# Operand planes cut block by block, x turned by VectorE and loaded ahead, MLP outputs side by side in one PSUM bank

## The chip, the cores and the metric

The kernel runs on one core of one Trainium2 chip. The metric is the device time of one execution in microseconds; the profile is of one execution of its own, whose time stands beside its span below.

## What is computed

A recommendation tower for 1024 samples. 39 embedding rows of 32 numbers are looked up for each sample and stacked to `e` (1024, 39, 32). A compressed interaction network of two layers works on it, each of them

```
def _cin_layer(h0, h, W):
    F0, Fi = (h0.shape[1], h.shape[1])
    K = W.shape[1]
    Wr = W.reshape(F0, Fi, K)
    return jnp.einsum('bid,bjd,ijk->bkd', h0, h, Wr)
conv1 = _cin_layer(x, x, W1)          # W1 (39*39, 128)
hidden1 = conv1[:, :half, :]          # half = 64
final1 = conv1[:, half:, :]
conv2 = _cin_layer(x, hidden1, W2)    # W2 (39*64, 128)
z = jnp.sum(jnp.concatenate([final1, conv2], axis=1), axis=2)
```

and a small MLP finishes: `h = [z, dense_ctx]` (208), `relu(h @ W_top1 + b_top1)` (512), `relu(. @ W_top2 + b_top2)` (256), `. @ W_top3` (1). All is float32.

## The kernel before

**Groups.** The batch goes through in NK = 32 groups of G = 32 samples. The semaphores order everything; each engine has one program written out by hand, a loop over the groups k.

**GpSimd (L154 to L163)** gathers the embedding rows of group k with ten indirect DMAs of 128 rows each into `gath` (4 buffers). It waits for nothing but the buffer of four groups ago.

**SyncE (L165 to L189)** writes the gathered rows to a DRAM tensor `xs_d` as a table of 39 rows (one for each field) by COLS = 1024 values (32 samples by 32 dimensions), 4 KB a row, and the first rows once more behind them so that a field index may run past 39 (`write_rows`, four DMAs: L149 twice, L150, L152). Then it loads the table back five times, as five *planes* of 117 partitions by 1024 values (L183, 468 KB each): plane n holds on its partitions the fields f + first + step * block, for 39 values of f and 3 of block, with (first, step) from `SHIFTS`. The order in the queue for group k is: wait until the rows of k are written; planes 0, 1, 2 of k; wait for the gather of k+1 and write its rows; planes 3 and 4 of k. `op` has NO = 2 buffers, so the planes of k also wait for the products of k-2.

**VectorE (L191 to L230)** forms seven products of two planes each (`PRODUCTS`, in two halves: 14 instructions a group, L210, tile `z`). The first needs planes 0, 1 and 2, the fourth plane 3, the seventh plane 4. A product buffer is free once TensorE has used it for the group before (`s_main`).

**TensorE (L359 to L495)** sums weights times products into `bank_H` (`main`, 7 steps a group), which is the hidden layer of the group. One group later it transposes it (`transpose_hidden`, L369, into `bank_T`), multiplies it and x with x (`gram`, into `bank_G`), and every four groups (a chunk) it does conv2, final1 and the MLP out of the two banks `bank_C` (`behind(k)`). For `gram` it also transposes x of each group (`transpose_x`, L377, into `bank_X`), out of `xh`, which ScalarE's queue loads from `xs_d` (L255).

**ScalarE (L232 to L357)** empties PSUM: per group the hidden layer (`h_sb`), its transpose (`hx`), x out of `bank_X` into `hx` and into the block-diagonal `xblk` (`place_x`, 2 + 8 copies), and the results of `gram` into `pq` and `gq` (`copy_pg`). `load_x(k+1)` stands behind `place_x(k)`. Where `finished` and `copied` stand, the MLP steps take turns in the two banks, each step waiting for the copy of the step but one before.

The lines that decide how a plane is fetched are L172 (`bass.AP(tensor, offset, [[step, count], ...])`, slowest dimension first) and the destination, all 117 partitions of `op`:

```
return bass.AP(xs_d.tensor, (k * XROWS + first) * COLS, [[COLS, F], [step * COLS, BLOCKS], [1, COLS]])
sp.dma_start(op[:, k % NO, n, :], plane(k, first, step)).then_inc(s_op[k % NO][n], 16)
```

Of the kernel before, what the change touches and what calls it, by code (L numbers as in the profile page):

```python
def build(nc, ctxT, ids, base, table, w1a, w1b, ident, w2, w1fa, w1fb, wt1c, wt1f, bt1, wt2, bt2, wt3, out):
# [10 lines left out]
    P = 128  # L12
# [23 lines left out]
    XH = 2 * F  # L36
# [5 lines left out]
    TURN = max(first + (BLOCKS - 1) * step for first, step in SHIFTS)  # L42
    XROWS = F + TURN + 5

# [18 lines left out]
    with ExitStack() as ctx:  # L63
# [26 lines left out]
        xh = sb("xh", [XH, NO, HALF])  # L90
        z = sb("z", [ROWS, NP, COLS])
        h_sb = sb("h_sb", [P, HALF])
        hx = sb("hx", [P, 2, TILES, HXW])
# [13 lines left out]
        bank_X = pb("bank_X")  # L107
# [16 lines left out]
        s_xh = [sem(f"s_xh{n}") for n in range(NO)]  # L124
# [13 lines left out]
        block = ctx.enter_context(nc.Block())  # L138

# [25 lines left out]
        @block.sync  # L165
        def _(sp):
            sp.dma_start(ids_sb[:, :, :], ids).then_inc(s_ids, 16)
            sp.dma_start(base_sb[:, :], base).then_inc(s_ids, 16)

            def plane(k, first, step):  # L170

                return bass.AP(xs_d.tensor, (k * XROWS + first) * COLS, [[COLS, F], [step * COLS, BLOCKS], [1, COLS]])  # L172

            for k in range(NK):
                if k == 0:
                    write_rows(sp, 0)
# [3 lines left out]
                for n, (first, step) in enumerate(SHIFTS):  # L180
                    if n == 3 and 0 < k < NK - 1:
                        write_rows(sp, k + 1)
                    sp.dma_start(op[:, k % NO, n, :], plane(k, first, step)).then_inc(s_op[k % NO][n], 16)  # L183
                if k == 0:
                    write_rows(sp, 1)

            sp.wait_ge(s_fc, NM * NCH)
            sp.dma_start(out.rearrange("b o -> o b"), y_sb).then_inc(s_out, 16)
            sp.wait_ge(s_out, 16)  # L189

        @block.vector  # L191
        def _(dve):
# [5 lines left out]
            nc.vector.memset(xblk[:, :, :, :, :], 0.0).then_inc(s_clear, 1)  # L198
            nc.vector.memset(gq[:, :, :], 0.0)
            nc.vector.memset(pq[HID:P, IHI:ILO, :], 0.0).then_inc(s_clear, 1)  # L200

            for k in range(NK):
                for n, (a, b) in enumerate(PRODUCTS):
                    for i in FRESH[n]:
                        dve.wait_ge(s_op[k % NO][i], 16 * (k // NO + 1))
                    if k > 0:
                        dve.wait_ge(s_main, NP * (k - 1) + n + 1)
                    for h in range(2):
                        cols = slice(h * HALF, (h + 1) * HALF)
                        nc.vector.tensor_tensor(z[:, n, cols], op[:, k % NO, a, cols], op[:, k % NO, b, cols],  # L210
                                                ALU.mult).then_inc(s_z, 1)
                if k == 2:
# [6 lines left out]
            nc.vector.tensor_copy(h_sb[:, :], bank_H[k % 2][:, :]).then_inc(s_h, 1)  # L219
# [13 lines left out]
        def _(act):  # L233
# [16 lines left out]

            def load_x(k):
# [3 lines left out]
                act.dma_start(xh[:, k % NO, :], xs_d[k, 0:F, :].rearrange("f (h c) -> f h c", h=2)).then_inc(s_xh[k % NO], 16)  # L255

            def copy_hidden(k):
# [3 lines left out]
                copy(h_sb[:, :], bank_H[k % 2][:, :]).then_inc(s_h, 1)  # L261
# [8 lines left out]
            def place_x(k):  # L270
# [5 lines left out]
                src = bank_X[:, 0:TH * XH].rearrange("p (t f h) -> p t f h", t=TH, h=2)  # L276
                for h in range(2):
                    tiles = slice(h * TH, (h + 1) * TH)
                    copy(hx[:, k % 2, tiles, HID:HXW], src[:, :, :, h])
                    for g in range(G4):  # L280
                        part = slice(g * D, (g + 1) * D)
                        last = copy(xblk[part, k % 2, tiles, g, :], src[part, :, :, h])
                last.then_inc(s_xc, 1)

            def copy_pg(k):
                for j, (t0, t1) in enumerate(FILLS):
                    act.wait_ge(s_pg, NF * k + j + 1)
                    if k == 0 and j == 0:
                        act.wait_ge(s_clear, 2)
# [12 lines left out]
            def finished(c, n):  # L302
                act.wait_ge(s_fin, NM * c + n + 1)
                return bank_C[(NM * c + n) % 2]
# [36 lines left out]

            load_x(0)
            for k in range(NK + 1):
# [3 lines left out]
                if k < NK:  # L347
                    place_x(k)
                    if k + 1 < NK:
                        load_x(k + 1)  # L350
                else:
# [8 lines left out]
        def _(pe):  # L360
# [11 lines left out]
            def transpose_x(k):  # L372
                pe.wait_ge(s_xh[k % NO], 16 * (k // NO + 1))
                if k > 0:
                    pe.wait_ge(s_xc, k)
                for t in range(TH):
                    last = nc.tensor.transpose(bank_X[:, t * XH:(t + 1) * XH], xh[:, k % NO, t * P:(t + 1) * P], ident_f[0:XH, 0:XH])  # L377
                last.then_inc(s_xt, 1)

            def gram(k, j):  # L380
# [8 lines left out]
                for n, t in enumerate(range(t0, t1)):  # L389
                    last = matmul(bank_G[(NF * k + j) % 2][0:HXW, n * G4 * F:(n + 1) * G4 * F], hx[:, k % 2, t, :],  # L390
# [3 lines left out]
            def main(k, products):  # L394
                for n in products:
                    if n == 0 and k >= 2:
                        pe.wait_ge(s_h, k - 1)
                    pe.wait_ge(s_z, 2 * (NP * k + n + 1))
                    for h in range(2):
                        last = matmul(bank_H[k % 2][64 * h:64 * h + HID, :], w1s[:, n, :], z[:, n, h * HALF:(h + 1) * HALF],  # L400
# [3 lines left out]
            def copied(c, n):  # L404
                if NM * c + n > 0:
                    pe.wait_ge(s_fc, NM * c + n)
                return bank_C[(NM * c + n + 1) % 2]

            def conv2(c):
# [3 lines left out]
                bank = copied(c, -1)  # L413
                pe.wait_ge(s_pgc, NF * CHUNK * (c + 1))
                for f in range(ILO):
                    last = matmul(bank[0:K2, 0:CW], w2f[:, f, :], pq[:, f, at:at + CW], f == 0, f == ILO - 1)
                last.then_inc(s_fin, 1)

            def final1(c):
# [5 lines left out]
                bank = copied(c, 0)  # L425
                for f in range(THIRD):
                    for h in range(2):
                        last = matmul(bank[64 * h:64 * h + FIN1, 0:CW // 2], w1f[:, f, :],
# [3 lines left out]
            def mlp1(c):  # L432
                _, col = in_chunk(c)
                if c == 0:
                    pe.wait_ge(s_mlp, 16 * 7)
                for m in range(MC1):
                    cols = slice(m * P, (m + 1) * P)
                    if m == 0:
                        copied(c, 2)
                    bank = copied(c, 1 + m)  # L440
                    matmul(bank[:, 0:CW], wt1c_sb[:, cols], c2_sb[:, :], True, False)
                    matmul(bank[:, 0:CW], wt1f_sb[:, cols], f1_sb[:, col:col + CW], False, True).then_inc(s_fin, 1)

            def mlp2(c):
                for m in range(MC2):
                    bank = copied(c, 1 + MC1 + m)
                    for kc in range(MC1):
                        if m == 0:
                            copied(c, 3 + kc)
                        last = matmul(bank[:, 0:CW], wt2_sb[:, kc, m * P:(m + 1) * P], r1[:, kc, :], kc == 0, kc == MC1 - 1)  # L450
                    last.then_inc(s_fin, 1)

            def mlp3(c):
                bank = copied(c, 1 + MC1 + MC2)
                for kc in range(MC2):
                    copied(c, 3 + MC1 + kc)
                    last = matmul(bank[0:1, 0:CW], wt3_sb[:, kc:kc + 1], r2[:, kc, :], kc == 0, kc == MC2 - 1)
# [16 lines left out]
            for k in range(NK + 1):  # L474
# [6 lines left out]
                if k < NK:  # L481
                    transpose_x(k)
# [17 lines left out]
SHIFTS = [(0, 0), (3, 6), (4, 3), (17, 2), (0, 8)]  # L500
# [10 lines left out]
def pair_rows(fields):  # L511

    seen, direct, swapped = set(), [], []
    for a, b in PRODUCTS:
        for f in range(fields):
            for block in range(BLOCKS):
                p, q = ((f + first + step * block) % fields for first, step in (SHIFTS[a], SHIFTS[b]))
                new = (p, q) not in seen
                seen.update([(p, q), (q, p)])
# [74 lines left out]
```

## Time and profile before

| | |
|---|---|
| time, median of 3 runs | 476.08 us (475.7 to 476.29) |
| the profiled execution, own time | 475.04 us |
| its span, first to last instruction | 473.2 us |
| mean granted clock of TensorE | 0.982 of full |
| PE busy | 410.1 us (87%) |
| POOL busy | 312.3 us (66%) |
| DVE busy | 295.1 us (62%) |
| ACT busy | 285.7 us (60%) |
| HBM traffic | 90.76 MB read, 8.39 MB written |

PE is TensorE, POOL GpSimd, DVE VectorE, ACT ScalarE, SP SyncE; SPq and ACTq are DMA issues by those sequencers. Time between two gathers in which GpSimd's sequencer prepares the next is not in POOL's busy time but stands as "issue". The share of a DMA queue is the time that its packets took, over 16 DMA engines times the span.

### The profile page before, as it was taken

What the parts mean: (1) busy time and instruction counts of PE and PEld (TensorE: products, weight loads), DVE (VectorE), ACT (ScalarE), POOL (GpSimd) and SP (SyncE); (2) the same over time, 40 slices, a digit from 0 to 9 for tenths busy, and PEclk for the clock granted to TensorE, in tenths of its full rate; (3) what the DMA queues carried; (4) which work ended last, traced back from release to release, by engine and by line L of the source; (5) the groups of instructions that cost most, each with busy time, mean ns of one, the idle gap of its engine ahead of it and who ended that gap; (6) DMA issues with size and microseconds to landing.
All of it is one profiled execution on the core that took longest, in us unless ns stands there. A gap on an engine that the chain in (4) does not pass through costs nothing.

```text
span 473.2 us, 7913 instructions
## 1 busy us (share of the span) xinstructions
PE 410.1 (87%) x2688; PEld 229.4 (48%) x2688; DVE 295.1 (62%) x465; ACT 285.7 (60%) x934; POOL 312.3 (66%) x324
## 2 busy tenths in 40 slices
PE   0007598779998999999999999999999999999987
PEld 0002233235554565556555465556555655556576
DVE  3416578658567776765666667777776566668430
ACT  0012077576576747776777647774777677764752
POOL 4777777777777777777777777777777777700000
PEclk9999599898999999999999999999999999999999
DMA  8585687778887888878788888888887888887000
GB/s 226 131 210 160 185 268 242 202 219 253 211 247 230 273 208 217 270 221 232 210 245 230 231 224 253 236 249 220 240 241 209 224 246 240 235 248 239 3 1 0
DMA packets 43934, 99.69 MB, mean 211 GB/s; under 512 B 9803, under 2 KB 21973, under 8 KB 43766
## 3 DMA queue, kind: packets, MB, share of 16 engines
q1 hardware_dynamic: 29090, 85.25, 59.9%
q0 software_dynamic: 10240, 5.26, 8.2%
q10 hardware_dynamic: 4564, 8.68, 6.9%
q8 instruction: 21, 0.34, 0.3%
q14 instruction: 19, 0.16, 0.1%
HBM read 90.76 MB, written 8.39 MB: 210 GB/s over the span
## 4 chain that ended last, share of the span: by engine, by line
POOL 62%; issue 20%; PE 9%; DMA 5%; ACT 2%; DVE 1%; SPq 1%; DVEq 0%
POOL gath L161 62%; PE bank_C L362 4%; PE bank_H L362 3%; DMA op<-xs_d 2%; DMA gath<-in_table,ids_sb 2%; PE bank_G L362 1%; DMA xs_d<-gath 1%; DMA base_sb<-in_base 1%; DVE z L210 1%; ACT pq L249 1%; ACT gq L249 1%; PE bank_T L369 0%; ACT xblk L249 0%; SPq L183 0%; DVE gq L229 0%
## 5 line engine op out<-in xcount | busy, mean ns | idle before, releaser
L161 POOL DMA_INDIRECT gath<-in_table,ids_sb x320 | 312.1, 975 | 102.2 <-issue 97.2
L210 DVE TENSOR_TENSOR z<-op 117x512 f32<-117x512 f32 x448 | 280.7, 697 | 143.7 <-DMA op<-xs_d 136.8
L362 PE MATMUL bank_H<-z,w1s 117*64 117x512 f32 x896 | 223.9, 624 | 52.0 <-DVE z L210 51.2
L362 PEld LDWEIGHTS bank_H<-z,w1s 117*64 117x64 f32 x896 | 56.5, 139 | 146.1 <-issue 97.3
L362 PEld LDWEIGHTS bank_G<-xblk,hx 128*103 128x103 f32 x512 | 67.3, 169 | 50.9 <-issue 26.8
L362 PE MATMUL bank_G<-xblk,hx 128*103 128x156 f32 x512 | 83.6, 307 | 0.4 <-DVE gq L229 0.4
L249 ACT ACTIVATE gq<-bank_G 39x156 f32<-39x156 f32 (+5 forms) x279 | 77.8, 279 | 3.2
L249 ACT ACTIVATE hx<-bank_T 128x512 f32<-128x512 f32 x31 | 18.7, 602 | 94.5 <-PE bank_T L369 94.5
L249 ACT ACTIVATE xblk<-bank_X 32x156 f32<-32x156 f32 x256 | 74.3, 290 | 2.2
L249 ACT ACTIVATE pq<-bank_G 64x240 f32<-64x240 f32 (+1 forms) x192 | 64.5, 336 | 4.3 <-PE bank_G L362 0.8
L362 PE MATMUL bank_C<-pq,w2f 128*128 128x128 f32 x320 | 37.7, 278 | 0.2 <-ACT pq L249 0.2
L362 PEld LDWEIGHTS bank_C<-pq,w2f 128*128 128x128 f32 x320 | 36.4, 192 | 1.9 <-issue 1.9
L249 ACT ACTIVATE hx<-bank_X 128x156 f32<-128x156 f32 x64 | 19.2, 299 | 16.5 <-PE bank_X L377 16.1
L369 PEld LDWEIGHTS bank_T<-ident_f,h_sb 128*128 128x128 f32 x128 | 13.8, 143 | 27.1 <-issue 27.1
L369 PE MATMUL bank_T<-ident_f,h_sb 128*128 128x128 f32 x128 | 21.3, 289 | 0.0
L362 PE MATMUL bank_C<-r,wt_sb 128*128 128x128 f32 (+1 forms) x160 | 20.6, 275 | 0.2
L362 PE MATMUL bank_C<-c_sb,wt1c_sb 128*128 128x128 f32 x64 | 13.3, 289 | 8.4 <-ACT r L319 7.9
L249 ACT ACTIVATE h_sb<-bank_H 128x512 f32<-128x512 f32 x31 | 18.4, 594 | 1.1 <-PE bank_H L362 0.8
L249 ACT ACTIVATE c_sb<-bank_C 128x128 f32<-128x128 f32 x8 | 2.2, 277 | 27.7 <-PE bank_C L362 27.7
L362 PEld LDWEIGHTS bank_C<-r,wt_sb 128*128 128x128 f32 (+1 forms) x160 | 17.0, 170 | 2.4 <-issue 1.3
L249 ACT ACT_TABLE_LOAD x1 | 1.3, 1283 | 23.9 <-DMA xs_d<-gath 23.9
L362 PEld LDWEIGHTS bank_C<-c_sb,wt1c_sb 128*128 128x128 f32 x64 | 9.8, 190 | 10.1 <-ACT r L319 9.4
(22 smaller groups left out, 112.0 us busy)
## 6 DMA issues: line engine op xcount, KB each, us to landing
op<-xs_d SPq DMA_DIRECT2D x160, 468.0 KB
gath<-in_table,ids_sb POOLq DMA_INDIRECT x320
xh<-xs_d ACTq DMA_DIRECT2D x32, 156.0 KB
xs_d<-gath SPq DMA_DIRECT2D x32, 140.0 KB
xs_d<-gath SPq DMA_DIRECT2D x32, 100.0 KB
w2f<-in_w ACTq DMA_DIRECT2D x1, 1280.0 KB, 10.4
wt_sb<-in_wt ACTq DMA_DIRECT2D x1, 512.0 KB, 12.2
xs_d<-gath SPq DMA_DIRECT2D x32, 15.0 KB
```

Of the source, the lines that this page charges most:

```text
L161: pool.indirect_dma_start(out=gath[:, k % NG, j, :], out_offset=None, in_=table, in_offset=bass.IndirectOffsetOnAxis(ap=ids_sb[:, k, j:j + ...
L210: nc.vector.tensor_tensor(z[:, n, cols], op[:, k % NO, a, cols], op[:, k % NO, b, cols], ALU.mult).then_inc(s_z, 1)
L249: return nc.scalar.activation(dst, src, ACT.Copy)
L362: return nc.tensor.matmul(dst, lhsT, rhs, start=first, stop=last)
L369: last = nc.tensor.transpose(bank_T[:, t * P:(t + 1) * P], h_sb[:, t * P:(t + 1) * P], ident_f[:, :])
```

## The change

Five edits come together.

1. **Planes.** In `plane` the two outer dimensions change places: block is now the slowest, field the next. The partitions of a plane follow (block * 39 + f instead of f * 3 + block), as do the host's weight rows. `SHIFTS` has other values and a third entry, the number of blocks: the fifth plane has 2 (78 partitions), the others 3. The products and `main` of the seventh pair use 78 rows (`KROWS`). The largest shift grows from 21 to 33, so `write_rows` repeats 112 lanes (140 KB) instead of 80 (100 KB).
2. **x by VectorE.** `transpose_x`, `bank_X` and `xh` are gone. ScalarE's queue loads x into `xg`, with the dimension on the partition side split so that two VectorE transposes of 32x32 blocks a group, at the end of the group's products, write x straight into `hx`. The load is five DMAs a group (one of 128 partitions, four of 7) in place of one.
3. **Earlier.** x of group k+2 is loaded in ScalarE's iteration k, behind `copy_pg(k-1)`, and `place_x(k)` (now 4 copies of 312 values out of `hx`) stands behind that.
4. **Sample order.** The host permutes the samples in a group; `h_sb` is written in another order, and `main` reads `z` with a stride.
5. **MLP banks.** `step_bank`: the four outputs of the first MLP layer stand side by side in one bank and are read when all four are done; in the last chunk some steps get banks of their own.

```
-            def plane(k, first, step):
+            def plane(k, first, step, blocks):
-                return bass.AP(xs_d.tensor, (k * XROWS + first) * COLS, [[COLS, F], [step * COLS, BLOCKS], [1, COLS]])
+                return bass.AP(xs_d.tensor, (k * XROWS + first) * COLS, [[step * COLS, blocks], [COLS, F], [1, COLS]])
...
-                    sp.dma_start(op[:, k % NO, n, :], plane(k, first, step)).then_inc(s_op[k % NO][n], 16)
+                    sp.dma_start(op[0:F * blocks, k % NO, n, :], plane(k, first, step, blocks)).then_inc(s_op[k % NO][n], 16)
...
-SHIFTS = [(0, 0), (3, 6), (4, 3), (17, 2), (0, 8)]
+SHIFTS = [(0, 0, 3), (1, 9, 3), (3, 15, 3), (16, 6, 3), (0, 7, 2)]
...
+                for b in range(2):
+                    last = nc.vector.transpose(hx[:, k % 2, :, HID + b * XB:HID + (b + 1) * XB],
+                                               xg[:, k % NO, b, :].rearrange("p (t c) -> p t c", c=XB))
+                last.then_inc(s_xt, 1)
...
+            def lanes_x(k):
+                return bass.AP(xs_d.tensor, k * XROWS * COLS, [[COLS // G4, G4], [COLS, XB], [1, COLS // G4]])
+            def more_x(k, g):
+                return xs_d[k, XB:F, g * (COLS // G4):(g + 1) * (COLS // G4)]
             def load_x(k):
                 act.wait_ge(s_x[k % NX], written(k))
                 if k >= NO:
                     act.wait_ge(s_xt, k - NO + 1)
-                act.dma_start(xh[:, k % NO, :], xs_d[k, 0:F, :].rearrange("f (h c) -> f h c", h=2)).then_inc(s_xh[k % NO], 16)
+                act.dma_start(xg[:, k % NO, 0, :], lanes_x(k)).then_inc(s_xg[k % NO], 16)
+                for g in range(G4):
+                    act.dma_start(xg[g * XB:g * XB + F - XB, k % NO, 1, :], more_x(k, g)).then_inc(s_xg[k % NO], 16)
...
                 if k > 0:
                     copy_pg(k - 1)
+                if k + 2 < NK:
+                    load_x(k + 2)
                 if k < NK:
+                    place_x(k)
                     behind(k)
```

Two places show the order. The first is SyncE's queue for group 1 and the start of group 2, before:

```order
L183 DMA op<-xs_d 117x1x1024 [waits s_x1]
L183 DMA op<-xs_d 117x1x1024 x2
L149 DMA xs_d<-gath 112x320 [waits s_gath2]
L149 DMA xs_d<-gath 12x320
L150 DMA xs_d<-gath 1x256
L152 DMA xs_d<-gath 80x320
L183 DMA op<-xs_d 117x1x1024 x2
L183 DMA op<-xs_d 117x1x1024 [waits s_z,s_x2]
```

and the same place in the changed kernel:

```order
L192 DMA op<-xs_d 117x1x1024 [waits s_x1]
L192 DMA op<-xs_d 117x1x1024 x2
L158 DMA xs_d<-gath 112x320 [waits s_gath2]
L158 DMA xs_d<-gath 12x320
L159 DMA xs_d<-gath 1x256
L161 DMA xs_d<-gath 112x320
L192 DMA op<-xs_d 117x1x1024
L192 DMA op<-xs_d 78x1x1024
L192 DMA op<-xs_d 117x1x1024 [waits s_z,s_x2]
```

The order is the same; the repeat has 112 lanes and the fifth plane 78 partitions. The rows give the SBUF side of a plane only; its DRAM side is the line in `plane` quoted above.

The second place is ScalarE from the last copies of `copy_pg` to the next hidden layer, before:

```order
L249 ACTIVATE gq<-bank_G 13x13x8
L249 ACTIVATE h_sb<-bank_H 128x512 [waits s_ht,s_main]
L249 ACTIVATE hx<-bank_T 128x4x2x64 [waits s_pg,s_ht]
L249 ACTIVATE hx<-bank_X 128x4x39 [waits s_pg,s_xt]
L249 ACTIVATE xblk<-bank_X 32x4x39 x4
L249 ACTIVATE hx<-bank_X 128x4x39
L249 ACTIVATE xblk<-bank_X 32x4x39 x4
L255 DMA xh<-xs_d 78x512 [waits s_xt,s_x0]
L249 ACTIVATE pq<-bank_G 64x20x12 [waits s_pg]
```

and in the changed kernel:

```order
L267 ACTIVATE gq<-bank_G 13x13x8
L281 DMA xg<-xs_d 128x1x256 [waits s_xt,s_x0]
L283 DMA xg<-xs_d 7x256 x4
L267 ACTIVATE xblk<-hx 32x8x39 [waits s_pg,s_xt]
L267 ACTIVATE xblk<-hx 32x8x39 x3
L267 ACTIVATE h_sb<-bank_H 128x4x4x32 [waits s_ht,s_main]
L267 ACTIVATE hx<-bank_T 128x4x2x64 [waits s_pg,s_ht]
L267 ACTIVATE pq<-bank_G 64x20x12 [waits s_pg]
```

The load and the placing of x moved from behind the transposed hidden layer to ahead of `h_sb`.

## Rows read from the trace of the kernel before

**Rows 1.** The page: busy time by engine, and the chain by line

```profile
PE 410.1 (87%) x2688; PEld 229.4 (48%) x2688; DVE 295.1 (62%) x465; ACT 285.7 (60%) x934; POOL 312.3 (66%) x324
POOL 62%; issue 20%; PE 9%; DMA 5%; ACT 2%; DVE 1%; SPq 1%; DVEq 0%
```

**Rows 2.** Costliest groups: busy us, mean ns, idle before and its releaser

```profile
L161 POOL DMA_INDIRECT gath<-in_table,ids_sb x320 | 312.1, 975 | 102.2 <-issue 97.2
L210 DVE TENSOR_TENSOR z<-op 117x512 f32<-117x512 f32 x448 | 280.7, 697 | 143.7 <-DMA op<-xs_d 136.8
```

**Rows 3.** ScalarE's copy of the hidden layer, four groups apart

```profile
362.83 0.60 ACT L249 ACTIVATE h_sb<-bank_H 128x512 f32<-128x512 f32 x1
...
413.67 0.60 ACT L249 ACTIVATE h_sb<-bank_H 128x512 f32<-128x512 f32 x1
```

**Rows 4.** The page: DMA packets, queues (q1 SyncE's, q0 GpSimd's, q10 ScalarE's)

```profile
DMA packets 43934, 99.69 MB, mean 211 GB/s; under 512 B 9803, under 2 KB 21973, under 8 KB 43766
...
q1 hardware_dynamic: 29090, 85.25, 59.9%
q0 software_dynamic: 10240, 5.26, 8.2%
q10 hardware_dynamic: 4564, 8.68, 6.9%
```

**Rows 5.** DMA from 428 to 432 us: only planes in flight

```profile
DMA packets 304, 1.14 MB, mean 285 GB/s; under 512 B 26, under 2 KB 26, under 8 KB 304
...
q1 hardware_dynamic: 304, 1.14, 80.6%
```

**Rows 6.** DMA from 160 to 164 us, q1 alone

```profile
q1 hardware_dynamic: 277, 0.98, 67.3%
```

**Rows 7.** Stretches: PE, PEld, DVE, ACT, POOL busy, clock, DMA share, GB/s

```profile
24.00:60.00 36.00, 17.36 (x60) 5.50 (x60) 16.18 (x26) 6.11 (x18) 27.17 (x29) 0.86 0.70 188
...
260.00:360.00 100.00, 97.44 (x653) 54.62 (x653) 69.50 (x111) 69.10 (x228) 76.22 (x79) 1.00 0.85 234
```

**Rows 8.** The chain from the gather of group 29 to its hidden layer

```profile
402.20 9.59 DMA op<-xs_d
...
417.45 0.27 PE bank_X L377 x4
```

**Rows 9.** First planes, first products

```profile
23.50 4.31 SPq L183 DMA_DIRECT2D op<-xs_d  x5
...
33.94 2.54 DVE L210 TENSOR_TENSOR z<-op 117x512 f32<-117x512 f32 x4 [16.29 <-DMA op<-xs_d]
```

**Rows 10.** Timeline of the end: last hidden layer, MLP steps, last gram and chunk

```profile
447.58 1.94 PE L362 MATMUL bank_H<-z,w1s 117*64 117x512 f32 x8
...
449.56 0.69 DVE L219 COPY h_sb<-bank_H 128x512 f32<-128x512 f32 x1 [6.58 <-PE bank_H L362]
...
452.23 0.49 PE L362 MATMUL bank_C<-c_sb,wt1c_sb 128*128 128x128 f32 x2 [1.12 <-ACT r L319]
...
455.45 1.75 PE L362 MATMUL bank_G<-xblk,hx 128*103 128x156 f32 x12
```

**Rows 11.** ScalarE and TensorE behind `copy_pg`, two kinds of groups

```profile
389.47 0.60 ACT L249 ACTIVATE h_sb<-bank_H 128x512 f32<-128x512 f32 x1
...
391.46 0.66 PE L369 MATMUL bank_T<-ident_f,h_sb 128*128 128x128 f32 x4
...
402.08 0.59 ACT L249 ACTIVATE h_sb<-bank_H 128x512 f32<-128x512 f32 x1
...
404.43 0.66 PE L369 MATMUL bank_T<-ident_f,h_sb 128*128 128x128 f32 x4
```

**Rows 12.** ScalarE's issue of x, and its copies by shape

```profile
407.07 0.31 ACTq L255 DMA_DIRECT2D xh<-xs_d  x1
L249 ACT ACTIVATE xblk<-bank_X 32x156 f32<-32x156 f32 x256 | 74.3, 290 | 2.2
L249 ACT ACTIVATE pq<-bank_G 64x240 f32<-64x240 f32 x64 | 23.2, 363 | 2.0 <-PE bank_G L362 0.4
```

More of the change, by code:

```diff
@@ L35, in build @@
     PL = len(SHIFTS)
-    XH = 2 * F
+    XB = 32
     HXW = HID + F
@@ L41, in build @@
     FRESH = [(0, 1, 2), (), (), (3,), (), (), (4,)]
-    TURN = max(first + (BLOCKS - 1) * step for first, step in SHIFTS)
-    XROWS = F + TURN + 5
+    TURN = max(first + (blocks - 1) * step for first, step, blocks in SHIFTS)
+    KROWS = [F * min(SHIFTS[a][2], SHIFTS[b][2]) for a, b in PRODUCTS]
+    XROWS = F + TURN + 3
     RING = 16
@@ L123, in build @@
         s_op = [[sem(f"s_op{n}_{i}") for i in range(PL)] for n in range(NO)]
-        s_xh = [sem(f"s_xh{n}") for n in range(NO)]
+        s_xg = [sem(f"s_xg{n}") for n in range(NO)]
         s_z = sem("s_z")
@@ L138, in build, with step_bank @@
         block = ctx.enter_context(nc.Block())
+        def step_bank(c, n):
+            step = (0, 1, 2, 2, 2, 2, 3, 3, 4)[n]
+            own = {3: bank_T, 4: bank_H[0], 5: bank_H[1], 7: bank_G[0]}
+            if c == NCH - 1 and n in own:
+                return own[n][:, 0:CW]
+            at = (n - {2: 2, 3: 6}.get(step, n)) * CW
+            return bank_C[(5 * c + step) % 2][:, at:at + CW]
         def in_chunk(c):
@@ L179, in _ @@
                     sp.wait_ge(s_z, 2 * NP * (k - NO + 1))
-                for n, (first, step) in enumerate(SHIFTS):
+                for n, (first, step, blocks) in enumerate(SHIFTS):
                     if n == 3 and 0 < k < NK - 1:
                         write_rows(sp, k + 1)
-                    sp.dma_start(op[:, k % NO, n, :], plane(k, first, step)).then_inc(s_op[k % NO][n], 16)
+                    sp.dma_start(op[0:F * blocks, k % NO, n, :], plane(k, first, step, blocks)).then_inc(s_op[k % NO][n], 16)
                 if k == 0:
@@ L275, in place_x @@
                     act.wait_ge(s_pg, NF * (k - 1))
[L276 to L282, printed above, removed]
+                for g in range(G4):
+                    part = slice(g * D, (g + 1) * D)
+                    last = copy(xblk[part, k % 2, :, g, :], hx[part, k % 2, :, HID:HXW])
                 last.then_inc(s_xc, 1)
@@ L346, in _ @@
                     copy_hiddenT(k - 1)
[L347 to L351, printed above, removed]
+                if k == NK:
                     behind(NK)
@@ L370, in transpose_hidden @@
                 last.then_inc(s_ht, 1)
[L372 to L378, printed above, removed]
             def gram(k, j):
@@ L514, in pair_rows @@
     for a, b in PRODUCTS:
[L515 to L519, printed above, removed]
+        for block in range(BLOCKS):
+            for f in range(fields):
+                used = block < min(SHIFTS[a][2], SHIFTS[b][2])
+                p, q = ((f + first + step * block) % fields for first, step, _ in (SHIFTS[a], SHIFTS[b]))
+                new = used and (p, q) not in seen
+                if used:
+                    seen.update([(p, q), (q, p)])
                 direct.append(p * fields + q if new else -1)
```

58 lines of the change are left out of this document (31 added, 27 removed).

## The prediction

> **What bounds the kernel now.** I read the page first. TensorE is busy 87% of the span, but the chain that ended last lies for 62% on GpSimd's gathers and for 20% on "issue" between them [rows 1]. The gathers wait for nothing once started: (312.1 + 97.2) / 32 = 12.8 us a group [rows 2]. Then the timeline: two copies of the hidden layer four groups apart are 50.84 us apart, 12.7 us a group [rows 3], with TensorE busy 97.44 of 100 us [rows 7]. So two engines run at almost one pace. VectorE is not a third: it waits 136.8 us for planes [rows 2].
>
> The third candidate is the DMA, and it needs more reading than a share. The queues' shares are of 16 engines. From 428 to 432 us only planes were in flight, three of them issued one behind another, and the queue's share was 80.6% [rows 5], which is 12.9 of 16 engines. The reader is to see that this is 13 full engines and three idle ones. The packets say the same. GpSimd's gathers have 10240 / 320 = 32 packets each: 16 with data, and 16 small ones that report an engine's share done [rows 4]. From 428 to 432 us 26 of 304 packets are under 512 B [rows 5]: two planes ended, 13 reports each. Over the run SyncE's queue has 29090 packets [rows 4]. Data account for 160 x 117 for planes, 32 x 205 for rows written and 257 for the rest: 25537. Of the 3553 left, 32 x (16 + 12 + 1 + 16) belong to the writes of 112, 12, 1 and 80 lanes, 33 to three single transfers, and 2080 = 160 x 13 to the planes. So a transfer is cut into equal shares along its outermost dimension: 16 where the count allows it, 13 for a plane (39 fields outside in DRAM, 117 partitions in SBUF), 12 for 12, 1 for 1. And three planes in flight did not reach the other three engines, so the shares always begin at the same engine.
>
> **The planes, the part that decides.** The changed `plane` has 3 outside in DRAM (2 for the fifth) and 39 inside; SBUF has 117 (78). Which number is cut? Before, a share was 3 fields x 3 blocks, a clean sub-block of both sides. Now 13 shares of 9 partitions would not be: 39 is no multiple of 9, so the fifth share would straddle two blocks. The only cuts that are plain sub-blocks on both sides divide 3 and 117, or 2 and 78. So I take 3 shares for four planes and 2 for the fifth, all on the first three engines.
>
> The Trainium skill (DMA: Bandwidth & Descriptors, "Why a DMA increments its semaphore by 16 and not by 1") states that the largest number up to 16 is taken that divides the slowest dimension of both patterns, and that the lowest-numbered engines serve it. The trace's 13, 12, 1 and 16 agree with it, and by it this change would fetch planes with 3 and 2 engines: the same sum as below. A rule by the SBUF side alone would fit the same rows, so they do not decide it.
>
> The price: the first engine then carries 4 x 39 + 39 = 195 rows of 4 KB a group, where it now carries 5 x 9 = 45. How long is one row? Over the whole run 59.9% x 16 x 473.2 us for 85.25 MB is 53.2 us per MB, 0.218 us for 4 KB [rows 4]; from 428 to 432 us it is 0.186 (80.6% x 64 us / 1.14 MB) [rows 5]; from 160 to 164 us 0.180 [rows 6]. All of these have 13 engines drawing on one memory at 234 to 285 GB/s [rows 5, 7]. Three engines draw under 80, so I go below the fastest: 0.165, with bounds 0.15 and 0.218. That gives 32.2 us a group (29.3 to 42.5).
>
> The same engine has other work. Gathers: 8.2% x 7571 us / 10240 = 0.06 us a packet, 20 a group, 1.2 us [rows 4]. Rows written: 15 pieces of 1280 B, at 53 us per MB 1.0 us. x: four shares of the 128-partition load and one each of the small ones put 36 KB on it, at q10's 60 us per MB [rows 4] 2.2 us. Together 4.4 us, so **36.6 us a group** (33.7 to 46.9).
>
> Is it a steady stream? The rows of k+1 are written behind planes 0 to 2 of k in the same queue; when they have landed SyncE may issue the planes of k+1, and planes 3 and 4 of k, 78 rows or 13 us on that engine, still stand there. Its other wait, the products of k-2, is older. So the engine has no gap, and the end is 32 x 36.6 = 1171 us after its start at about 25 us: first planes issued at 23.5 [rows 9], landing path included.
>
> After the last row: two half products of VectorE 1.4, the last step of `main` 1.0 (1.94 / 2), then what lies from the copy at 449.56 to the end, 23.6 us, less some 3.6 for the MLP steps of the chunk before [rows 10], which TensorE has long done by then: 22. TensorE would be busy a third of the time, and where it was 48% busy, at 24 to 60 us, its granted clock was 0.86 [rows 7]; I add 8 us for a lower clock. In all 25 + 1171 + 30 = 1226 of span, + 1.8 between span and own time: **1225 us**. The profiled run took 475.04, the median is 476.08; against 1225 that is nothing.
>
> The skill's 27 GiB/s per engine (same page, "Specifications") would be 0.141 us a row and, as an estimate, 1080 us; no stretch here was that fast.
>
> **The other edits**, worth something only if the planes keep 13 engines. On TensorE the transposes of x go, 0.27 us of chain a group [rows 8], 1.1 per chunk, and the 1.12 us for a bank in the first MLP layer [rows 10]: 50.84 becomes 48.6 us a chunk. GpSimd keeps its 51.2, so only the end gains: three groups x 0.27 and about 0.6 in the last chunk, where the wait is halved by ScalarE's copies. The wait in chunk 6 is not won: `place_x(31)` now stands ahead of those copies. The two 32x32 transposes of VectorE have no row; even at a product's 0.70 us [rows 2] each they fit in its 4.3 us of waiting a group. The fifth plane saves 156 KB a group, the repeat adds 40. ScalarE: 10 copies of 0.29 become 4 of 312 values, by the rows for 156 and 240 values 0.43 each, 1.7 us [rows 12]; but they and five issues of 0.31 (1.55) move ahead of `h_sb`.
>
> **Rivals.** (a) *Faster*: SyncE's plane is cut by its SBUF side, 117 and 78 into 13. Gathers bound, the end gains 0.8 + 0.6: 476.08 - 1.4 = 474.7 us. For it: 13 fits all rows; against: the straddling share. (b) *Same*: as (a), but ScalarE's later `h_sb` costs the end about what it gains, 476. (c) *Slower, but little*: as (a), and the moved 3.3 us of ScalarE arrive in full. `h_sb` ended at 390.07 and TensorE wanted it at 391.46, 1.4 us of slack; 402.67 to 404.43 gives 1.8 [rows 11], 0.7 with the shorter MLP step. Three groups of four would be late by 1.9, 2.6 and 1.6; the fourth hides it behind conv2. 48.6 + 6.1 = 54.7 us a chunk, over GpSimd's 51.2 from a lateness of 2.6 on: 3.5 x 7 chunks = +24, 500 us. Against it: the issue at 407.07 ran while copies stood in ScalarE's queue.
>
> **How the numbers follow.** Three engines 0.82, (a) 0.07, (b) 0.05, (c) 0.06. Within the first, 0.15 us a row gives 32 x 33.7 + 57 = 1135, 0.2 gives 32 x 43.4 + 57 = 1446, and 0.218 would give 1558, which I think unlikely with so little on the memory. The range 1130 to 1450 leaves out the rivals and little else. This kernel is measured to about 0.2%. Faster 0.07, same 0.05, slower 0.88.
>
> **What the new profile would show.** Right: the DMA share falls to a fifth while the time more than doubles; reports per plane 3 (2 for the fifth); the chain is planes nearly throughout; VectorE waits some 900 us for planes; GpSimd now waits for its buffers; TensorE busy a third, its clock below 0.98 on average. Row time 0.15 to 0.2 us in SyncE's queue. Wrong: 13 reports a plane, a share near 0.8 and gathers still on the chain; or shares that move on from engine to engine, so that planes in flight together fill more than three.

## The result and the profile after

The changed kernel takes **1147.92 us** (median of 4 runs, 1146.78 to 1148.65) against 475.89 us of the kernel before in the same rounds (474.77 to 476.29): ratio 2.413, 95% interval 2.408 to 2.418. Slower by 672 us, in the direction and by the mechanism forecast, 77 us under the predicted 1225. The profiled execution took 1147.66 us. Ratios here and below, and the differences in microseconds that are drawn from ratios, use only those executions of a kernel that were not in its slower state; the medians are of all executions.

The page of the changed kernel, in the order of [rows 1, 4, 2]: span, busy times, DMA packets, queues, the chain by engine and by line, and the groups that matter.

```profile
span 1145.8 us, 7635 instructions
PE 517.5 (45%) x2560; PEld 253.7 (22%) x2560; DVE 318.1 (28%) x530; ACT 260.8 (23%) x742; POOL 315.9 (28%) x324
...
DMA packets 45180, 95.86 MB, mean 84 GB/s; under 512 B 8779, under 2 KB 26965, under 8 KB 45014
q1 hardware_dynamic: 27234, 81.45, 18.5%
q0 software_dynamic: 10240, 5.26, 3.3%
q10 hardware_dynamic: 7668, 8.68, 2.6%
...
SPq 57%; DMA 39%; PE 1%; issue 1%; POOL 1%; ACT 0%; DVE 0%; DVEq 0%
...
L389 PE MATMUL bank_H<-z,w1s 117*64 117x512 f32 (+1 forms) x896 | 310.9, 817 | 617.2 <-DVE z L220 615.8
L220 DVE TENSOR_TENSOR z<-op 117x512 f32<-117x512 f32 (+1 forms) x448 | 281.4, 692 | 799.2 <-DMA op<-xs_d 799.2
L170 POOL DMA_INDIRECT gath<-in_table,ids_sb x320 | 315.7, 987 | 636.7 <-DMA xs_d<-gath 542.3
...
L226 DVE STREAM_TRANSPOSE hx<-xg 128x256 f32<-128x256 f32 x64 | 24.3, 416 | 0.0
```

TensorE is busy longer at a lower clock, VectorE by its new transposes (24.3 us); the rest of the growth is waiting. VectorE waits 799.2 us for planes, where it waited 136.8 [rows 2]. GpSimd, which waited for nothing [rows 2], now waits 542.3 us for the rows written to `xs_d`, that is for its buffers. Less is moved (81.45 MB against 85.25 in SyncE's queue), at a share of 18.5% against 59.9% [rows 4].

Three stretches by window, to be read beside [rows 7]: busy time of PE, PEld, DVE, ACT, POOL, then the granted clock, the DMA share and GB/s.

```profile
24.00:60.00 36.00, 8.66 (x24) 2.28 (x24) 8.15 (x14) 0.00 (x0) 27.16 (x30) 0.95 0.31 88
500.00:600.00 100.00, 46.03 (x246) 24.03 (x248) 26.60 (x45) 21.25 (x63) 26.30 (x27) 0.73 0.24 83
1000.00:1100.00 100.00, 48.17 (x256) 24.84 (x256) 28.13 (x48) 27.65 (x78) 0.00 (x0) 0.76 0.20 78
```

The two later stretches, half a run apart, look alike. The DMA share stands at 0.20 to 0.31 where it was 0.70 to 0.85, with a third to a half of the bytes per second.

**How many engines serve a plane.** Two short DMA stretches, to be read as [rows 5] was: first 622 to 628 us, planes of 117 rows alone, then 1100 to 1106 us with the fifth plane (78 rows) among them.

```profile
DMA packets 121, 0.47 MB, mean 78 GB/s; under 512 B 3, under 2 KB 8, under 8 KB 121
...
q1 hardware_dynamic: 121, 0.47, 19.3%
```

```profile
DMA packets 97, 0.39 MB, mean 64 GB/s; under 512 B 3, under 2 KB 3, under 8 KB 97
...
q1 hardware_dynamic: 97, 0.39, 15.9%
```

19.3% of 16 engines is 3.09 engines, though planes stood one behind another in the queue, and one plane's end shows as 3 packets under 512 B, the reports. The 113 packets of 2 KB and more in those 6 us took 3.09 x 6 / 113 = 0.164 us each. In the second stretch the share is 2.5 engines, between 3 and 2. The reports say it exactly. Over the run: 27234 packets less 17472 rows of planes (128 x 117 + 32 x 78), 7584 pieces written (32 x 237) and 257 others leave 1921; the writes report 32 x (16 + 12 + 1 + 16) and 33 more, 1473, as in the prediction. The rest is **448 = 128 x 3 + 32 x 2**. That is the forecast cut to the packet. It is also what the Trainium skill (DMA: Bandwidth & Descriptors, "Why a DMA increments its semaphore by 16 and not by 1") gives for 3 against 117 and 2 against 78.

**The chain** through one group in the steady part (start, length, who):

```profile
585.81 12.97 DMA xs_d<-gath
598.80 0.69 SPq L192
599.54 4.74 SPq L192
604.32 7.20 SPq L192
611.56 6.20 SPq L158
617.81 1.24 SPq L158
619.10 0.25 SPq L159
619.39 13.30 DMA xs_d<-gath
632.70 0.69 SPq L192
```

One group takes 632.70 - 598.80 = 33.90 us. The first plane's issue takes SyncE 0.69 us, the following ones, for transfers of the same form, 4.74 and 7.20. So SyncE isn't slow; it is held while the planes ahead are worked off. The written rows then need 13.30 us to land, as some two planes still stand ahead of them in the queue (78 rows x 0.164 = 12.8 us). SPq 57% and DMA 39% in the chain are therefore read as one thing, the first engines' queue, and a reader who took the 57% for SyncE's own work would look in the wrong place.

The timeline of VectorE and ScalarE at the end, beside [rows 10]; in brackets the idle time before a row and what ended it:

```profile
1107.48 3.70 DVE L220 TENSOR_TENSOR z<-op 117x512 f32<-117x512 f32 x6 [16.79 <-DMA op<-xs_d]
...
1119.69 1.29 DVE L220 TENSOR_TENSOR z<-op 78x512 f32<-78x512 f32 x2 [2.48 <-DMA op<-xs_d]
...
1143.94 0.27 ACT L267 ACTIVATE top<-bank_C 1x128 f32<-1x128 f32 x1 [0.47 <-PE bank_C L389]
```

The last plane is there at 1119.7 us, and the span ends 26.1 us later.

### The profile page after: what moved, and what is told of

The parts are those of the page before. It is cut to its first block, busy times and chain, and to the rows that moved or that the text cites. A ratio compares the mean times of both kernels' runs of the same rounds, so it can differ in the third digit from the quotient of the medians.

```text
span 1145.8 us, 7635 instructions
## 1 busy us (share of the span) xinstructions
PE 517.5 (45%) x2560; PEld 253.7 (22%) x2560; DVE 318.1 (28%) x530; ACT 260.8 (23%) x742; POOL 315.9 (28%) x324
## 3 DMA queue, kind: packets, MB, share of 16 engines
q1 hardware_dynamic: 27234, 81.45, 18.5%
q0 software_dynamic: 10240, 5.26, 3.3%
q10 hardware_dynamic: 7668, 8.68, 2.6%
## 4 chain that ended last, share of the span: by engine, by line
SPq 57%; DMA 39%; PE 1%; issue 1%; POOL 1%; ACT 0%; DVE 0%; DVEq 0%
DMA xs_d<-gath 36%; SPq L192 35%; SPq L158 20%; DMA op<-xs_d 2%; SPq L159 1%; PE bank_C L389 1%; POOL gath L170 1%; DMA base_sb<-in_base 0%; PE bank_G L389 0%; DMA gath<-in_table,ids_sb 0%; PE bank_H L389 0%; ACT xblk L267 0%; DVE gq L247 0%; ACT pq L267 0%; ACT gq L267 0%
## 5 line engine op out<-in xcount | busy, mean ns | idle before, releaser
L389 PE MATMUL bank_H<-z,w1s 117*64 117x512 f32 (+1 forms) x896 | 310.9, 817 | 617.2 <-DVE z L220 615.8
L220 DVE TENSOR_TENSOR z<-op 117x512 f32<-117x512 f32 (+1 forms) x448 | 281.4, 692 | 799.2 <-DMA op<-xs_d 799.2
L170 POOL DMA_INDIRECT gath<-in_table,ids_sb x320 | 315.7, 987 | 636.7 <-DMA xs_d<-gath 542.3
L389 PEld LDWEIGHTS bank_H<-z,w1s 117*64 117x64 f32 (+1 forms) x896 | 68.4, 172 | 774.8 <-issue 515.5
L267 ACT ACTIVATE xblk<-hx 32x312 f32<-32x312 f32 x128 | 59.6, 465 | 500.2 <-issue 499.0
L389 PE MATMUL bank_G<-xblk,hx 128*103 128x156 f32 x512 | 92.0, 327 | 0.4 <-DVE gq L247 0.4
L389 PEld LDWEIGHTS bank_G<-xblk,hx 128*103 128x103 f32 x512 | 74.0, 183 | 62.6 <-issue 53.9
L267 ACT ACTIVATE hx<-bank_T 128x512 f32<-128x512 f32 x31 | 18.5, 597 | 47.7 <-PE bank_T L396 47.7
L389 PE MATMUL bank_C<-r,wt_sb 128*128 128x128 f32 (+1 forms) x152 | 26.5, 335 | 1.7 <-ACT r L345 1.6
L226 DVE STREAM_TRANSPOSE hx<-xg 128x256 f32<-128x256 f32 x64 | 24.3, 416 | 0.0
L389 PE MATMUL bank_C<-gq,w1f 112*64 112x64 f32 x416 | 16.3, 246 | 0.0
L389 PEld LDWEIGHTS bank_C<-gq,w1f 112*64 112x64 f32 x416 | 15.2, 159 | 1.8 <-issue 1.6
## 6 DMA issues: line engine op xcount, KB each, us to landing
wt_sb<-in_wt ACTq DMA_DIRECT2D x1, 512.0 KB, 11.9
```

Of the source, the lines that this page charges most:

```text
L170: pool.indirect_dma_start(out=gath[:, k % NG, j, :], out_offset=None, in_=table, in_offset=bass.IndirectOffsetOnAxis(ap=ids_sb[:, k, j:j + ...
L220: nc.vector.tensor_tensor(z[0:KROWS[n], n, cols], op[0:KROWS[n], k % NO, a, cols], op[0:KROWS[n], k % NO, b, cols], ALU.mult).then_inc(s_z, 1)
L226: last = nc.vector.transpose(hx[:, k % 2, :, HID + b * XB:HID + (b + 1) * XB], xg[:, k % NO, b, :].rearrange("p (t c) -> p t c", c=XB))
L267: return nc.scalar.activation(dst, src, ACT.Copy)
L389: return nc.tensor.matmul(dst, lhsT, rhs, start=first, stop=last)
```

## The experiments

Ratios are to the kernel before, timed on the same chip in the same rounds. Where an edit changes the order of a plane's rows, or the number of its transfers, the host's weight rows or the counts that VectorE waits for are changed to match; these lines are not shown.

**1. All edits but the order of the plane.** The changed kernel, with field outermost again (the fifth plane 3 blocks, as it must be for one form, and the host's weight rows to match); x, order, sample order and MLP banks as changed.

```
-                return bass.AP(..., [[step * COLS, blocks], [COLS, F], [1, COLS]])
+                return bass.AP(..., [[COLS, F], [step * COLS, blocks], [1, COLS]])
-SHIFTS = [(0, 0, 3), (1, 9, 3), (3, 15, 3), (16, 6, 3), (0, 7, 2)]
+SHIFTS = [(0, 0, 3), (1, 9, 3), (3, 15, 3), (16, 6, 3), (0, 7, 3)]
```

> The changed kernel with only the planes as before: field outside and block inside, partition f * 3 + block, fifth plane with three blocks again (its shift 7 kept). The four other edits stay. Theory A (a transfer is cut along its outermost dimension, so 13 shares come back): 474 to 480 us, 13 reports a plane. Theory B (the 672 us come from the x loads, the VectorE transposes or the order on ScalarE): it stays near 1148 us or gives back only part.

Measured: 492.47 us (491.17 to 494.42), ratio 1.037 (1.034 to 1.040), above the 474 to 480 expected. So the planes account for 655 of the 672 us, and the other edits are no gain: they cost 17 us. The page's chain by engine, and two rows of the timeline where TensorE waits:

```profile
PE 54%; ACT 13%; POOL 12%; issue 9%; ACTq 8%; DMA 3%; SPq 0%; DVE 0%
```

```profile
303.88 0.66 PE L396 MATMUL bank_T<-ident_f,h_sb 128*128 128x128 f32 x4 [1.29 <-ACT h_sb L267]
...
316.67 0.66 PE L396 MATMUL bank_T<-ident_f,h_sb 128*128 128x128 f32 x4 [1.42 <-ACT h_sb L267]
```

GpSimd fell from 62% of the chain [rows 1] to 12%; TensorE, ScalarE and ScalarE's issues took its place. TensorE waits 1.29 and 1.42 us for `h_sb` in these groups; over the run the waits for it add up to:

```profile
PE bank_T L396 <- ACT h_sb L267: 33.2, 23, 3.5
```

33.2 us in 23 waits. This is the mechanism of rival (c), which was priced at 24 us; experiments 5 to 9 show that it is not the whole of the 17.

**2. The order of the plane alone.** The kernel before with one line (and the weight rows of the host to match):

```
-                return bass.AP(..., [[COLS, F], [step * COLS, BLOCKS], [1, COLS]])
+                return bass.AP(..., [[step * COLS, BLOCKS], [COLS, F], [1, COLS]])
```

> The kernel before with only the order of the two outer plane dimensions exchanged (and the weight rows with it), five planes of three blocks. Theory A: the first three engines carry 5 x 39 = 195 rows each, as in the changed kernel, so 1140 to 1150 us. Theory B: near 476 us.

Measured: 1115.74 us (1114.28 to 1117.63), ratio 2.347 (2.339 to 2.354), 24 us below the range expected. Its queue on the page:

```profile
q1 hardware_dynamic: 27490, 85.25, 19.8%
```

Less 25537 packets of data and 1473 reports of the other transfers this leaves 480 = 160 x 3. The same bytes as before, in another order of two dimensions, take 2.35 times as long. The remaining 32 us to the changed kernel, which the expectation left out, are 1.0 us a group. What the changed kernel puts more on the first engine is x, 36 pieces of 1 KB (32 + 4) in place of 6 of 2 KB, and the longer repeat; no run takes the two apart.

**3. Only the fifth plane on two shares.** If the first engines' load is the matter, their load should set the time. Four planes are loaded as three transfers of 39 rows each (13 shares), the fifth as in the changed kernel:

```
-                    sp.dma_start(op[0:F * blocks, k % NO, n, :], plane(...)).then_inc(...)
+                    if blocks == 2:
+                        sp.dma_start(op[0:F * blocks, k % NO, n, :], plane(...)).then_inc(...)
+                        continue
+                    for block in range(blocks):
+                        sp.dma_start(op[F * block:F * (block + 1), k % NO, n, :],
+                                     xs_d[k, first + step * block:first + step * block + F, :]).then_inc(...)
```

> The changed kernel; the four planes of three blocks are fetched as three transfers of 39 rows each (13 shares each), the fifth stays one transfer with block outside (2 shares). Theory A: the first engine carries 4 x 9 + 39 = 75 rows a group, 75 x 0.162 + 2.1 = 14.3 us, so 32 x 14.3 + 60 = 515 us (500 to 530). A theory in which the cost goes by bytes or by the number of slow planes (4 of 5 mended, so a fifth of 672 left) says 476 + 134 = 610.

Measured: 675.67 us (674.37 to 679.65), ratio 1.423 (1.417 to 1.429). Both numbers missed. The page's queue, then its DMA from 310 to 318 us and from 325 to 330 us:

```profile
q1 hardware_dynamic: 31842, 81.46, 45.1%
```

```profile
DMA packets 632, 1.48 MB, mean 185 GB/s; under 512 B 145, under 2 KB 321, under 8 KB 631
...
q1 hardware_dynamic: 439, 1.32, 72.5%
```

```profile
DMA packets 133, 0.26 MB, mean 53 GB/s; under 512 B 37, under 2 KB 83, under 8 KB 132
...
q1 hardware_dynamic: 104, 0.24, 12.3%
```

The cut is as said: 31842 - 25313 - 1473 = 5056 = 384 x 13 + 32 x 2 reports. So is the load, 12 x 3 + 39 = 75 rows on the first engine. The row time was not: the two kinds of stretch alternate, one with the 13 engines in use (about 0.29 us for 4 KB), one in which two engines of 16 finish the fifth plane alone. Over the run 4 KB take 0.2445 us, and 75 x 0.2445 = 18.3 us a group. The group's pace in the chain is 20.4, which leaves 2.1 us for other work, as in the changed kernel (2.2, below). With the row time of its own run the sum holds; one row time for all mixtures does not.

**4. Every plane as transfers of one block**: the order by block in SBUF kept, 14 transfers of 39 rows a group.

```
+                    for block in range(blocks):
+                        sp.dma_start(op[F * block:F * (block + 1), k % NO, n, :],
+                                     xs_d[k, first + step * block:first + step * block + F, :]).then_inc(...)
```

> The changed kernel with every plane fetched as one transfer per block, 39 rows of 4 KB each, 14 transfers a group in place of 5. Addresses in DRAM, partitions in SBUF and the order of the rows are those of the changed kernel, and all its other edits stay. Theory A (number of shares): 13 shares each, 470 to 482 us. Theory C (the order of the addresses is what is slow, each engine writing neighbouring partitions): near 1148 us.

Measured: 494.56 us (485.36 to 497.65, too scattered for an interval; 1.04 times the 475.19 beside it), above the 470 to 482 expected. Within the scatter that is experiment 1, but with a `plane` in the changed order of rows. It is the split of a transfer that costs, not the order in which addresses are visited.

**5 to 7. Where the 17 us of the other edits lie.** Experiment 5 is experiment 1 with `place_x(k-1)` behind `copy_hidden(k-1)` and `load_x(k+1)` behind `copy_hiddenT`, both off the way of `h_sb`; 6 is the same move on experiment 4; 7 moves the load alone and leaves `place_x(k)` where the change put it.

```
+                if k > 0:
+                    place_x(k - 1)
                 if 0 < k < NK:
                     copy_hiddenT(k - 1)
+                if k + 1 < NK:
+                    load_x(k + 1)
...
-                if k + 2 < NK:
-                    load_x(k + 2)
                 if k < NK:
-                    place_x(k)
                     behind(k)
```

In 7 the lines with `place_x` stay as in the change.

> The kernel of the first experiment (planes as before, the four other edits kept, 492.5 us) with two of ScalarE's pieces moved: x of group k-1 is placed right behind the copy of its hidden layer, where ScalarE waits for TensorE's transposes anyway, and x is loaded one group ahead, behind the transposed hidden layer. Theory D (the 17 us are TensorE waiting for h_sb, which stands behind five issues and four copies): the wait of bank_T for h_sb goes from 33 us to near nothing and the time to 473 to 478 us. Theory E (the 17 us are DMA traffic, 1 KB pieces and the longer repeat): 488 us or more.

Measured: 483.14 us (477.28 to 486.44), ratio 1.010 (1.004 to 1.016).

> The kernel of the fourth experiment (one transfer per block, 494.6 us) with the same move on ScalarE. It moves 116 KB a group less than the kernel before and TensorE has 2.2 us less work per four groups. Theory D: 471 to 476 us, level with or just under the kernel before, since the gathers keep their 12.8 us a group. Theory E: 490 us.

Measured: 482.1 us (481.15 to 489.09), ratio 1.012 (1.006 to 1.018). Its chain:

```profile
DMA 31%; POOL 28%; SPq 15%; PE 13%; issue 11%; DVE 0%; ACT 0%; DVEq 0%
```

> The kernel of the first experiment with x loaded one group ahead, behind the transposed hidden layer; the placing stays ahead of h_sb. It takes the five issues (2.1 us) and the wait for the rows of group k+2 off the way to h_sb, and leaves the four copies (1.9 us) and their wait for VectorE's transposes. If the issues and that wait are the greater part: 476 to 482 us; if the copies are: 485 to 492 us.

Measured: 480.34 us (476.96 to 486.97, 10 runs), ratio 1.008 (1.005 to 1.012). By the ratios the move gives back 13 us in 7 and 13 in 5, and the two intervals overlap. Since 7 leaves `place_x` ahead of `h_sb`, it is the load of x (its five issues and its wait for the rows of k+2) that delayed `h_sb`, and not the four copies. The waits agree, with the caution that the profiled execution of 7 took 485.46 us, longer than its median: where experiment 1 had 33.2 us, 7 has

```profile
PE bank_T L395 <- ACT h_sb L267: 2.5, 8, 0.5
```

But none of the three is back at 475, and 5 and 6 miss the 473 to 478 and 471 to 476 us expected. In 6 TensorE waits 2.0 us in all for `h_sb`, and the chain is DMA and SyncE's issues, 46%. By line:

```profile
POOL gath L170 28%; DMA xs_d<-gath 27%; SPq L193 11%; PE bank_H L392 6%; PE bank_C L392 4%; PE bank_G L392 3%; SPq L158 2%; DMA op<-xs_d 2%; DMA gath<-in_table,ids_sb 2%; SPq L159 1%; DMA base_sb<-in_base 1%; PE bank_T L399 1%; DVE gq L249 0%; DVE z L222 0%; ACT top L269 0%
```

Of the 31% of DMA 27 are the landing of the written rows, which stand behind planes in SyncE's queue as in the changed kernel; the load of x itself is not on the chain. Half of the theory held, and a second cost was left.

**8. One block a transfer, but 3 outermost.** To tell the number of shares from the number of transfers: experiment 4 with the same 39 rows written as 3 x 13 in DRAM.

```
-                                     xs_d[k, first + step * block:first + step * block + F, :]).then_inc(...)
+                                     bass.AP(xs_d.tensor, (k * XROWS + first + step * block) * COLS,
+                                             [[COLS, 3], [3 * COLS, 13], [1, COLS]])).then_inc(...)
```

> The kernel of the fourth experiment, again 14 transfers of 39 rows a group into the same partitions, but each written as 3 times 13 rows in DRAM (rows 0, 3, 6, ... then 1, 4, 7, ...; the weight rows follow). Theory A (the outermost count sets the shares): 3 shares each, 14 x 13 = 182 rows a group on the first engine, 182 x 0.164 + 2.1 = 31.9 us, so 1070 to 1100 us. Theory C (the size of a transfer or the order of its addresses): about 495 us, as with 39 in one dimension.

Measured: 1086.67 us (1084.01 to 1088.48), ratio 2.283 (2.273 to 2.294). Page: the queue and the chain.

```profile
q1 hardware_dynamic: 28130, 81.45, 19.5%
...
SPq 54%; DMA 39%; PE 2%; issue 2%; POOL 1%; ACT 0%; DVE 0%; DVEq 0%
```

28130 - 25313 - 1473 = 1344 = 448 x 3 reports. Same kernel, same transfers, same bytes as experiment 4: 494.56 becomes 1086.67 us by the DRAM side's outermost count alone, with 14 x 13 = 182 rows on the first engine. The SBUF side is 39 in both, so the rule by that side alone, which the prediction could not exclude and the result already spoke against, is refuted. (The order in which the 39 rows are taken changes with the count; experiment 4 has shown that such an order does not cost by itself.)

**9. x in sixteen shares.** A candidate for the second cost: 13 engines carry the planes, and the loads of x (128 partitions as 4 x 32 in DRAM, four shares, and 7 rows, seven shares) stand on the same first engines. Experiment 5 with the large load as four transfers of 32 rows:

```
-                act.dma_start(xg[:, k % NO, 0, :], lanes_x(k)).then_inc(...)
                 for g in range(G4):
+                    act.dma_start(xg[g * XB:(g + 1) * XB, k % NO, 0, :],
+                                  xs_d[k, 0:XB, g * (COLS // G4):(g + 1) * (COLS // G4)]).then_inc(...)
```

> The kernel of the fifth experiment (483.1 us) with the large x load of a group, 128 partitions in 4 shares, written as four transfers of 32 rows, which are cut into 16 shares each. Same bytes, three more issues. Theory F (what is left over 475 us is the load of the first engines: 45 plane rows at 0.223, 16 written pieces, 10 gather pieces and 36 x pieces are some 14 us a group against 12.8 of the gathers): the first engine loses 24 of 36 x pieces, 1.3 us a group, and the time falls to 474 to 479 us. Theory G (it is something else, the longer repeat or the order on ScalarE): 481 us or more.

Measured: 474.16 us (471.54 to 480.48, 12 runs), ratio 0.996 (0.993 to 0.9995). By the ratios 7 us less than experiment 5, with three issues more; the two intervals do not touch. ScalarE's queue and the chain:

```profile
q10 hardware_dynamic: 9588, 8.69, 7.2%
```

```profile
POOL 64%; issue 20%; PE 10%; DMA 4%; DVE 1%; SPq 0%; ACT 0%; POOLq 0%
```

Before, that queue had 4564 packets [rows 4], of them 32 x (78 + 13) for x, so 1652 for the weights. With 1652 taken off, the 7668 of the changed kernel are 32 x (128 + 4 + 28 + 28): 128 pieces and four reports for the load of 128 partitions, 28 and 28 for the four of 7 rows. The 9588 here are 32 x (128 + 64 + 28 + 28), sixteen each for four loads. The DMA has 4% of the chain, where experiment 6 had 31%, and GpSimd's gathers bound the kernel as before [rows 1].

**10. The MLP banks alone**: the kernel before with `step_bank`.

```
-                bank = copied(c, 1 + m)
-                    matmul(bank[:, 0:CW], wt1c_sb[:, cols], c2_sb[:, :], True, False)
+                    matmul(step_bank(c, 2 + m), wt1c_sb[:, cols], c2_sb[:, :], True, False)
```

> The kernel before with the MLP edit alone (four outputs in one bank, own banks in the last chunk). TensorE gains 1.1 us per four groups, GpSimd keeps 51.2 us per four groups and the DMA engines their load: 474 to 475.5 us, a gain of 0 to 0.3%, won in the last chunk.

Measured: 472.83 us (469.89 to 477.84, 10 runs), ratio 0.992 (0.989 to 0.995), a gain of 4 us and more than expected. Experiment 9 contains this edit and is no faster, so the new way of x brings nothing that these runs show. The timeline of the last chunk, beside [rows 10]:

```profile
448.55 0.69 DVE L228 COPY h_sb<-bank_H 128x512 f32<-128x512 f32 x1 [6.30 <-PE bank_H L372]
...
451.03 1.14 ACT L329 ACTIVATE r<-bank_C,bt_sb 128x128 f32<-128x128 f32 x4 [0.25 <-PE bank_C L372]
...
453.44 1.75 PE L372 MATMUL bank_G<-xblk,hx 128*103 128x156 f32 x12
```

The last gram starts 4.89 us after the last `h_sb`, where it took 5.89: the wait of 1.12 us for a bank in the first layer is gone. With 1.0 us at which the whole stands earlier the gram starts 2.0 us earlier, and the span is 2.5 us shorter (470.7). Where the other 0.5 us come from wasn't taken apart.

**11. The best of all parts**: experiment 9 with the shifts, and so the repeat of 80 lanes, of before.

```
-    XROWS = F + TURN + 3
+    XROWS = F + TURN + 5
-SHIFTS = [(0, 0, 3), (1, 9, 3), (3, 15, 3), (16, 6, 3), (0, 7, 3)]
+SHIFTS = [(0, 0, 3), (3, 6, 3), (4, 3, 3), (17, 2, 3), (0, 8, 3)]
```

> The ninth kernel of this list with the shifts of the kernel before as well, so that the largest is 21 and not 33 and the repeated lanes are 80 and not 112 (40 KB a group less, two written pieces fewer per engine): x by VectorE in 16 shares, place behind hidden, MLP banks, planes as before. By Theory F another 0.12 us a group on the first engine: 473 to 477 us.

Measured: 472.98 us (467.13 to 476.1), ratio 0.990 (0.984 to 0.996), with this chain:

```profile
POOL 45%; PE 30%; issue 15%; DMA 6%; DVE 1%; ACTq 1%; ACT 1%; SPq 1%; DVEq 0%
```

It beats both kernels, the one before by 1%. Its interval overlaps those of experiments 9 and 10, so how much of this the shifts add, and whether it is better than the MLP banks alone, is open.

## Why the prediction came out as it did

- **The tail: 30 us forecast, 26.1 measured.** The 8 us added for a low clock were too many: in the last fortieth of the span (the row's last digit, tenths) the clock is at 0.9 again. With 77 us and 4 us less the terms give 1147: they add up to 1227.8, for which the prediction wrote 1225.

```profile
PEclk9967766677776767777767776777776677777779
```

- **No gap in the engine's queue: right.** The rows had landed and SyncE issued again at 598.80 us, and its next two issues were held for 4.74 + 7.20 = 11.9 us, about the 13 us for which the planes 3 and 4 of the group before were forecast to stand there still. Not forecast was that SyncE is held in its issues, so that the chain reads SPq 57% instead of "planes nearly throughout".
- **Signs.** GpSimd waits for its buffers: right. VectorE's wait was put at 900 us and is 799, for the most part as the groups are shorter (77 us). TensorE was to be busy "a third" and is 45%: the work was counted at full clock, but the granted clock was 0.741 on average, and a matmul of `main` took 817 ns.
- **The other edits.** Costed at a small gain, they lose 17 us at 13 shares (experiment 1). The prediction had one of the mechanisms as rival (c), with a third of the 0.18 that it gave to 13 shares, and at 24 us. Five issues of ScalarE were put at 1.55 us and take 2.3, as the timeline of the changed kernel's ScalarE shows:

```profile
632.70 0.53 ACTq L281 DMA_DIRECT2D xg<-xs_d  x1
633.26 1.79 ACTq L283 DMA_DIRECT2D xg<-xs_d  x4
```

  And it missed the second cost, the x load on the first engines, though it put that load at 2.2 us a group itself: it used this only for the case of three shares. At 13 shares the first engine had 45 x 0.217 = 9.8 us of planes, 1.0 of writes, 1.2 of gathers and 0.7 of x, 12.7 us a group, which is GpSimd's pace of 12.8. With x at 2.2 it is 14.2. Such a sum overstates, as the 4.4 us did: 1.4 us a group over GpSimd's pace would be 45 us, and experiment 5 lies 5 above the kernel before. So that a third resource was close to full before, behind "POOL 62%", is an estimate; what experiment 9 shows is that 24 pieces of x fewer on the first engines take 7 us off and the DMA out of the way. The parts nearly close: 13 us for the order of the load and 7 for its shares, less 4 that the MLP banks gain, are 16 of the 17. The new copies took 0.465 us where 0.43 was said, VectorE's transposes 0.416 where 0.70 was the bound.

## What to carry to other kernels

Before two dimensions of a transfer change places, work out into how many equal shares each side's outermost dimension divides; where the host fixes the order of partitions, one transfer per block keeps the shares (494.56 against 1147.92 us here). A DMA share of the page is of 16 engines: compare it with the shares that the transfers have, and count on the first engines all that small counts put there, since 13 of 16 engines are full at a share of 81%, and 3 of 16 at 19%. And an edit hidden by a disaster is judged only without it: here a change of one line cost 655 us, and behind it the order of a load 13 and its shares 7 more, while another edit gained 4.

## What the runs showed of the hardware

- Issues of like planes by SyncE took 0.69, 4.74 and 7.20 us, one behind another, in the changed kernel: with transfers of three shares pending, the engine that issues was held.
- The number of shares was the largest up to 16 that divides the outermost count of both sides in every transfer counted: 39 and 117 gave 13, 3 and 117 gave 3, 2 and 78 gave 2, 4 and 128 gave 4, 32 and 32 gave 16, 3 and 39 gave 3.
- 4 KB in SyncE's queue took 0.164 us with three engines drawing, 0.217 on average with 13, and about 0.29 in a stretch of experiment 3 at 185 GB/s. A lower rate over all did not mean a shorter row.
- TensorE's granted clock was 0.73 and 0.76, a mixture of its two levels, in the two later stretches, where it was 46 and 48% busy, and 1.00 where it was 97% busy [rows 7]; but it was 0.95 at 24 to 60 us, where it was 24% busy. The slower matmuls (817 ns a matmul of `main`) cost little outside the tail, since TensorE waited 615.8 us for VectorE.
